# The last tile of every 32 fetched row by row from SyncE and ScalarE, GpSimd gathering 31

### What does this kernel compute?

```python
def _L1_gnn_ref(x, edge_index, edge_attr, msg_w, msg_b, upd_w, upd_b):
    src, dst = edge_index[0], edge_index[1]
    for l in range(3):
        x_i = x[dst]
        x_j = x[src]
        m_in = jnp.concatenate([x_i, x_j, edge_attr], axis=1)   # 64 + 64 + 16 columns
        m = jax.nn.relu(m_in @ msg_w[l] + msg_b[l])
        agg = jax.ops.segment_sum(m, dst, num_segments=12500)
        x = jax.nn.relu(jnp.concatenate([x, agg], axis=1) @ upd_w[l] + upd_b[l])
    return x
```

### Which lines change?

Of every 32 tiles the last (tile 15 of buffer 1, which belongs to half q = 3) is no longer gathered by GpSimd. Its 128 rows are fetched with 128 DMAs of one row each, from row numbers that are loaded from a small list into registers: 64 from SyncE, in two groups of 32, and 64 from ScalarE, eight after each of the copies of pairs 3 to 10. VectorE's add of q = 3 also waits for both sets. SyncE's loads of `idx` and `edge_f` for buffer 0 of the next iteration now stand between its two groups of rows.

```diff
--- before.py
+++ after.py
@@ -53,6 +53,9 @@
 KE = 3 * DE + 3
 WR = 64
 N_WE = 9
+RS = PART // 2
+RG = 16
+ROWS_AT = (3, 4, 5, 6, 7, 8, 9, 10)
 
 
 class Chain:
@@ -81,7 +84,7 @@
     return value if isinstance(value, int) else engine.snap(value)
 
 
-def build(nc, x, src_cols, dst_cols, dst_flat, dst_first, dst_last, edge_t, attn_l, attn_r,
+def build(nc, x, src_cols, src_rows, dst_cols, dst_flat, dst_first, dst_last, edge_t, attn_l, attn_r,
           w_ij, w_e, w_u, b_u, masks, out):
     ds = bass.ds
     ctx = ExitStack()
@@ -116,6 +119,7 @@
         relc = sb("relc", [PART, 2, K])
         idx = sb("idx", [PART, 2, K], I32)
         edge_f = sb("edge_f", [WR, 2, K, PART], BF16)
+        row_idx = sb("row_idx", [1, 2, PART], I32)
         block_row = sb("block_row", [1, TILES + K], I32)
         hot_t = sb("hot_t", [PART, 2, 2, 2 * PART], BF16)
         iota_i = sb("iota_i", [PART, 2 * PART], I32)
@@ -288,6 +292,9 @@
 
         s_rows = [[sem(f"s_rows_{b}{h}") for h in range(2)] for b in range(2)]
         s_edge = [sem(f"s_edge{b}") for b in range(2)]
+        s_rowi = sem("s_rowi")
+        s_rowx = sem("s_rowx")
+        s_rowa = sem("s_rowa")
         s_relc = sem("s_relc")
         s_hot = sem("s_hot")
         s_t = sem("s_t")
@@ -413,22 +420,55 @@
                 sp.wait_ge(s_p3, n * PH + (PH + GU))
                 load_weights(n + 1)
 
+            row_regs = [sp.alloc_register(f"row{k}") for k in range(RG)]
+
             def edge(layer):
-                def load(i, first):
+                for u in range(GU):
+                    sp.wait_ge(s_qt[u], layer * (16 * GI) + 16 * (GI + 1))
+                hold_waits(sp, s_past[4])
+
+                def load(i, g, first, b):
+                    if not first:
+                        for h in range(2):
+                            sp.wait_ge(s_rows[b][h], g * (16 * (H - h * b)))
+                            hold_waits(sp, s_past[4])
+                    sp.dma_start(idx[:, b, :], src_cols[:, ds((i * 2 + b) * K, K)]).then_inc(s_idx[b], 16)
+                    if not first:
+                        sp.wait_ge(s_pre, g * 16 + (8 * b - 8))
+                        hold_waits(sp, s_past[4])
+                    cols = ds((i * 2 + b) * (K * PART), K * PART)
+                    sp.dma_start(edge_f[0:3 * DE, b, :, :].rearrange("p t e -> p (t e)"), e_parts[:, cols]
+                                 ).then_inc(s_edge[b], 16)
+
+                def row_list(i, g, b):
+                    sp.dma_start(row_idx[:, b, :], src_rows[:, ds(i * PART, PART)]).then_inc(s_rowi, 16)
+
+                def some_rows(lo):
+                    for k in range(lo, lo + RS // 2, RG):
+                        at = load_rows(sp, row_regs, row_idx, 1, k)
+                        for j in range(RG):
+                            sp.dma_start(rows[k + j:k + j + 1, 1, K - 1, :], q_table[ds(at[j], 1), :]
+                                         ).then_inc(s_rowx, 16)
+
+                def body(i, first, last):
                     g = held(sp, layer * ITERS + i)
-                    for b in range(2):
-                        if not first:
-                            for h in range(2):
-
-                                sp.wait_ge(s_rows[b][h], g * (16 * H))
-                        sp.dma_start(idx[:, b, :], src_cols[:, ds((i * 2 + b) * K, K)]).then_inc(s_idx[b], 16)
-                        if not first:
-
-                            sp.wait_ge(s_pre, g * 16 + (8 * b - 8))
-                        cols = ds((i * 2 + b) * (K * PART), K * PART)
-                        sp.dma_start(edge_f[0:3 * DE, b, :, :].rearrange("p t e -> p (t e)"), e_parts[:, cols]
-                                     ).then_inc(s_edge[b], 16)
-                iterations(sp, ITERS, load)
+                    load(i, g, first, 1)
+                    if not first:
+                        sp.wait_ge(s_add, g * 4)
+                        hold_waits(sp, s_past[4])
+                    row_list(i, g, 1)
+                    sp.wait_ge(s_rowi, g * 16 + 16)
+                    hold_waits(sp, s_past[4])
+                    some_rows(PART - RS)
+                    if not last:
+                        load(i + 1, held(sp, g + 1), False, 0)
+                    some_rows(PART - RS // 2)
+
+                load(0, held(sp, layer * ITERS), True, 0)
+                body(0, True, False)
+                with sp.Fori(1, ITERS - 1) as i:
+                    body(i, False, False)
+                body(ITERS - 1, False, True)
 
             phases(sp, node, edge)
 
@@ -507,7 +547,7 @@
                                 pool.wait_ge(s_add, held(pool, g * 4 + (2 * b + h - 3)))
                             if h == 0 or not first:
                                 hold_waits(pool, s_past[0])
-                            gather(rows, q_table, b, h * H, h * H + H, s_rows[b][h])
+                            gather(rows, q_table, b, h * H, h * H + H - h * b, s_rows[b][h])
                 iterations(pool, ITERS, gathers)
 
             phases(pool, node, edge)
@@ -516,6 +556,7 @@
         @block.scalar
         def _(act):
             regs = [act.alloc_register(f"tile_block{k}") for k in range(K)]
+            row_regs = regs
             act.wait_ge(s_const, 1)
 
 
@@ -675,6 +716,17 @@
                                 act.wait_ge(s_pre, g16 + (p - 1))
                             nc.scalar.copy(hot_t[:, p % 2, :, :].rearrange("p a b -> p (a b)"), t_bank(p)
                                            ).then_inc(s_tc, 1)
+                            if p in ROWS_AT:
+                                n = ROWS_AT.index(p)
+                                if n == 0:
+                                    act.wait_ge(s_rowi, g * 16 + 16)
+                                    hold_waits(act, s_past[3])
+                                if n % 2 == 0:
+                                    at = load_rows(act, row_regs, row_idx, 1, n * RG // 2)
+                                for j in range(n % 2 * RG // 2, n % 2 * RG // 2 + RG // 2):
+                                    k = n // 2 * RG + j
+                                    act.dma_start(rows[k:k + 1, 1, K - 1, :], q_table[ds(at[j], 1), :]
+                                                  ).then_inc(s_rowa, 16)
                 iterations(act, ITERS, halves)
                 g4 = held(act, layer * (4 * ITERS) + 4 * ITERS)
                 part_hi(g4, -1)
@@ -1310,7 +1362,10 @@
                                 accumulate(g32, q - 2, old, t, t + 1, start=first and q == 2)
                             prepare(q + 1, nxt, t, t + 1)
                         dve.wait_ge(s_pre, g16 + 4 * (q + 1))
-                        dve.wait_ge(s_rows[b][h], g * 128 + 128)
+                        dve.wait_ge(s_rows[b][h], g * (16 * (H - h * b)) + 16 * (H - h * b))
+                        if q == 3:
+                            dve.wait_ge(s_rowx, g * (16 * RS) + 16 * RS)
+                            dve.wait_ge(s_rowa, g * (16 * RS) + 16 * RS)
                         v.tensor_tensor(pre_bank(q), rows[:, b, h * H:h * H + H, :], pre_bank(q), ALU.add
                                         ).then_inc(s_add, 1)
 
@@ -1347,6 +1402,12 @@
     engine.sem_inc(past, 1)
 
 
+def load_rows(engine, regs, row_idx, b, at):
+
+    engine.load(regs, row_idx[0:1, b, at:at + RG])
+    return [engine.snap(r, min_val=0, max_val=N - 1) for r in regs]
+
+
 def load_blocks(engine, regs, block_row, at, n):
 
     engine.load(regs[:n], block_row[0:1, bass.ds(at, n)])
@@ -1381,6 +1442,7 @@
     arrays = {
         "x": np.asarray(x),
         "src_cols": src_p.reshape(TILES, PART).T,
+        "src_rows": src_p.reshape(TILES, PART)[2 * K - 1::2 * K].reshape(1, -1),
         "dst_cols": tiles.T,
         "dst_flat": np.concatenate([np.full(1, -1, dst.dtype), dst_p, np.full(1, -1, dst.dtype)])[None],
         "dst_first": tiles[:, 0][None],
```

### Where does the old version spend its time?

One profiled execution on the slowest core, in us unless ns is written; L12 is line 12 of the kernel. 1 busy time (PEld: TensorE's weight loads), 2 busy tenths in 40 slices (PEclk: granted clock), 3 DMA queues, 4 the chain that ended last, 5 costly groups with the idle time before them and its releaser, 6 DMA issues.

```text
span 9162.4 us, 305438 instructions
## 1 busy us (share of the span) xinstructions
PE 6871.3 (75%) x103650; PEld 5753.5 (63%) x103650; DVE 6386.8 (70%) x24530; ACT 3117.5 (34%) x7253; POOL 6645.8 (73%) x6813
## 2 busy tenths in 40 slices
PE   3444444444388888888888888988888889888897
PEld 2333333343277777777757777777776777777775
DVE  7777777777766676667766667676776666676766
ACT  2343343434233333333333333333333333333333
POOL 5777777777467777777757777777765777777773
PEclk8666666666657666666776666566667675666656
DMA  4222222222111111111111111111111111111111
GB/s 66 39 40 39 39 39 39 40 39 39 37 41 37 36 37 36 36 37 36 37 37 36 36 36 37 36 36 37 36 33 39 37 36 36 37 36 37 36 36 46
DMA packets 423383, 349.00 MB, mean 38 GB/s; under 512 B 243053, under 2 KB 301325, under 8 KB 423055
## 3 DMA queue, kind: packets, MB, share of 16 engines
q0 software_dynamic: 212992, 220.23, 13.6%
q1 hardware_dynamic: 210319, 127.86, 5.4%
HBM read 307.59 MB, written 40.00 MB: 38 GB/s over the span
## 4 chain that ended last, share of the span: by engine, by line
PE 33%; POOL 32%; issue 17%; DVE 10%; ACT 3%; DVEq 2%; DMA 2%; ACTq 0%; POOLq 0%; SPq 0%
POOL rows_raw L456 32%; PE ps L915 11%; PE ps L874 8%; PE ps L911 7%; PE ps L890 4%; ACT hot_t L676 3%; DVE ps L1314 2%; DVEq L1352 2%; DVE shared L1267 1%; DMA rows_raw<-x_ext,idx 1%; DVE agg_raw L1278 1%; DVE shared L1266 1%; PE ps L826 1%; PE ps L812 1%; PE ps L799 1%
## 5 line engine op out<-in xcount | busy, mean ns | idle before, releaser
L456 POOL DMA_INDIRECT rows_raw<-q_table,idx x4992 | 4740.9, 950 | 1549.4 <-issue 1503.8
L1278 DVE TENSOR_TENSOR agg_raw<-agg_raw,ps 128x128 f32 x4992 | 1410.4, 283 | 1471.7 <-PE ps L874 938.1
L915 PE MATMUL ps<-shared,hot_t 128*128 128x64 bf16 x29952 | 2293.5, 228 | 0.0
L456 POOL DMA_INDIRECT rows_raw<-x_ext,idx x1664 | 1818.7, 1093 | 583.7 <-issue 583.7
L911 PE MATMUL ps<-w_e,edge_f 51*128 51x64 bf16 x14976 | 1569.8, 223 | 800.4 <-ACT hot_t L676 793.3
L874 PE MATMUL ps<-shared 128*128 128x64 bf16 x29952 | 1882.1, 230 | 19.2 <-DVE agg_raw L1278 18.1
L915 PEld LDWEIGHTS ps<-shared,hot_t 128*128 128x128 bf16 x29952 | 1562.1, 118 | 387.9
L874 PEld LDWEIGHTS ps<-shared 128*128 128x128 bf16 x29952 | 1704.5, 125 | 21.9 <-DVE agg_raw L1278 21.6
L676 ACT COPY hot_t<-ps 128x512 bf16<-128x512 bf16 x2496 | 1397.5, 590 | 837.7 <-PE ps L890 835.3
L911 PEld LDWEIGHTS ps<-w_e,edge_f 51*128 51x128 bf16 x14976 | 846.2, 108 | 1237.5 <-ACT hot_t L676 876.8
L1267 DVE TENSOR_SCALAR shared<-iota,relc 128x256 bf16<-128x256 bf16 x5016 | 1493.4, 298 | 0.0
(11 more groups left out here) (164 smaller groups left out, 5284.1 us busy)
## 6 DMA issues: line engine op xcount, KB each, us to landing
rows_raw<-q_table,idx POOLq DMA_INDIRECT x4992
edge_f<-e_parts SPq DMA_DIRECT2D x312, 192.0 KB
rows_raw<-x_ext,idx POOLq DMA_INDIRECT x1664
e_parts<-x_t_raw SPq DMA_DIRECT2D x104, 192.0 KB, 2.1
x_t_raw<-in_edge_t SPq DMA_DIRECT2D x104, 128.0 KB
q_table<-shared SPq DMA_DIRECT2D x75, 128.0 KB, 2.0
idx<-in_src_cols SPq DMA_DIRECT2D x416, 8.0 KB
x_ext<-xs_t SPq DMA_DIRECT2D x2, 1617.0 KB, 21.7
```

The lines of the kernel that those rows point to most:

```text
L456: nc.gpsimd.indirect_dma_start(dest[:, b, t, :], None, table, IndirectOffsetOnAxis(ap=idx[:, b, t:t + 1], axis=0)).then_inc(s, 16)
L915: last = nc.tensor.matmul(o, hot_t[:, p % 2, tt, j * PART:(j + 1) * PART], win[:, H * (q % 2) + t, j * PW + s * D:j * PW + (s + 1) * D], s ...
L1278: v.tensor_tensor(a, a, agg_slot(tau)[:, :, 0:D], ALU.add).then_inc(s_acc, 1)
```

### What were the times without the change?

| | us |
|---|---|
| time before, median of 3 runs | 9157.59 (9152.11 to 9160.63) |
| the profiled execution's own time | 9164.23 |
| its span in the profile | 9162.4 |
| TensorE matmul busy | 6871.3 (75%) |
| VectorE busy | 6386.8 (70%) |
| GpSimd busy | 6645.8 (73%) |
| ScalarE busy | 3117.5 (34%) |
| mean granted TensorE clock | 0.652 of full speed |

### Faster or slower?

New time over old: 1.1798, so slower.

The kernel with the change takes 10,809.97 us (median of 4 runs, 10,804.89 to 10,812.96) against 9,159.11 us before (median of 4 runs as well): a ratio of 1.1798, with a 95% interval of 1.178 to 1.1816. It is 1,651 us slower, 10.6 us for each of the 156 iterations.

What follows compares the result with a forecast made beforehand. The loop of TensorE, ScalarE and VectorE was taken as nearly the bound; ScalarE's issues add 4.3 us in two of four halves, 8.6 us an iteration, 1,340 us over 156, less about 100: 10,400 us, between 9,500 and 11,500.

Steps and rivals of the forecast that it cites:

- GpSimd's relief is worth hardly more than 87 us, and not 195: Message layers: one gather less of 32 frees 195 us of GpSimd, but hardly more than the 87 us VectorE waited can be collected.
- 0.33 us for each row on ScalarE, register loads included: ScalarE's single-row DMAs: each issue takes 0.33 us with address arithmetic and register loads, 21 us for 64 rows an iteration.
- ScalarE's 6 operations of 0.59 us in a half come on top of the issues: From an add's end to ScalarE's last copy: 6 operations (3.5 us) plus 24 issues (7.9 us), 11.5 us.
- there is room for 8 issues after the last copy of a half: ScalarE, after a half's last copy: 8 issues fit where it stood idle 4.25 us.
- The forecast's half: Two of four halves: 11.5 us to ScalarE's last copy, about 2.5 us after it, 0.7 us of add: 14.7 us.
- the rest after the last copy: Between ScalarE's last copy and the add in a slowed half: about 2.5 us, an estimate.
- an idler TensorE may be granted more clock and give back about 100 us: The other two halves run as before, or slightly faster with more TensorE clock; about 100 us taken off.
- SyncE's 64 rows take 21 us and fit in its idle time: SyncE's 64 single-row DMAs an iteration take 21 us and fit in its idle time.

### Why was the prediction right in direction and short in size?

The forecast was 10,400 us, between 9,500 and 11,500; the kernel took 10,810 us. That is 1,651 us more than before where 1,243 had been forecast, or 10.6 us an iteration where the forecast had 8.0.

**Main cause.** The change puts 64 DMA issues an iteration on ScalarE, in order with the copies that TensorE needs. An issue takes about 0.35 us of ScalarE's own time and the load of 16 row numbers about 1.1 us more. ScalarE becomes the bound of the two of four halves (8 tiles each, q = 0 to 3) that hold most of them: VectorE's adds, one at the end of each half, lay 10.2 us apart and now end a half of 14.7 us (q = 1) and one of 16.4 us (q = 2). With SyncE's rows taken away and ScalarE's left, the kernel still took 10,858 us; with ScalarE's taken away and SyncE's left, 9,218 us, against 9,165 us before the change on the same chip. With ScalarE's 64 issues spread in fives and sixes over twelve pairs instead of eight after each of eight, it took 9,814 us instead of 10,858.

**That GpSimd's relief is worth hardly more than 87 us, and not 195: right.** The forecast held that the loop of TensorE, ScalarE and VectorE was itself nearly the bound, since the adds had waited only 86.9 us for gathered rows. With 31 gathers and the last tile's rows brought by one plain DMA the kernel gained 47 us (0.5%, interval 0.2 to 0.8%).

**0.33 us for each row on ScalarE, register loads included: too low.** The rows behind it were two single-row issues at fixed addresses, 0.33 us apart. Eight rows took about 2.8 us, and where a register load preceded them 4.3 us (1.1 of load and 3.1 to 3.3 of issues). The three groups between a half's first operation and its last copy take 2.8 + 4.3 + 2.8 = 9.9 us, where the forecast had 7.9.

**That ScalarE's 6 operations of 0.59 us in a half come on top of the issues: too high.** ScalarE's next DMA issue starts about 0.29 us after an operation has started, while that still runs (operation at 6015.52, issue at 6015.81), so about 1.4 us of the 3.5 us overlap. Together ScalarE needs 12.0 us from the half's first operation to the end of its last copy; the forecast had 11.5.

**That there is room for 8 issues after the last copy of a half: this is the step that failed.** Before the change ScalarE stood idle 4.25 us there. But once ScalarE is the last to finish, its last copy ends 1.6 us before the add begins (6011.03 and 6012.60, at the end of q = 1), and the group that follows it, with its load, takes 4.4 us (until 6015.41). Half q = 2 therefore starts 2.2 us late (the add of q = 1 ends at 6013.30, ScalarE's next operation starts at 6015.52). The slack that was to hide these issues was measured in the schedule that they replaced. For q = 1 the delay was 0.7 us. The forecast's half was 14.7 us for both: 1.7 us short for q = 2, or 0.27 ms over 156 iterations. For q = 1 it hit 14.7 by luck: the late start (0.7 us) and ScalarE's 12.0 us instead of 11.5 were missing from it, and the rest after the last copy, put at 2.5 us, was 1.6 us.

**That an idler TensorE may be granted more clock and give back about 100 us: wrong.** The halves q = 3 and q = 0, without issues between most copies, took 20.4 us for two, as before (10.2 each), and the mean granted clock fell, from 0.652 to 0.597. These 0.6 us an iteration did not come. With the 1.7 us of q = 2 and 10.2 instead of 10.4 us for each of the two halves before, this makes 2.7 us, which accounts for the gap between the forecast's 8.0 and the measured 10.6 us an iteration.

**That SyncE's 64 rows take 21 us and fit in its idle time: half right.** At 0.46 us a row its 64 rows take 29 us, not 21. Alone (ScalarE's left out) they cost 100 us over the kernel without single-row DMAs; beside ScalarE's longer iterations no such cost is seen.

The Trainium skill, "Perfetto Trace Analysis", section "DMA Instruction — HWDGE (DVE, Sync)", says that the issuing sequencer is held while descriptors are made and is only afterwards "free for the next instruction". By that, issues on one engine queue up behind each other and ahead of its other work, and the trace agrees: eight in 2.8 us, with the next copy only behind them. The same section says that the block that makes the descriptors is locked for one user at a time; with SyncE issuing rows too, seven of ScalarE's took 2.43 us, and 2.43 us without, so no such loss is seen here.

### What carries over to other kernels?

A DMA issue is an instruction in its engine's stream: price it by the spacing of issues in a timeline, add the register loads, and sum them with the engine's other work between two results that others wait for. Slack read from the old schedule is no place to hide work once the engine becomes the last to finish. When a helper engine seems to set the pace, read how long the consumers really wait for it; that, not its work per item or its share of the chain, bounds what its relief can bring: here, with 31 gathers of 32, GpSimd's share of the chain behind the attention layer fell from 24.2% to 5.2%, and the time by 0.5%.

### What did the runs show of the hardware that was not expected?

TensorE's granted clock was not higher where TensorE idled more. The clock is given as a share of 2.4 GHz, so 0.50 is its lower level of 1.2 GHz. The first fence has windows of the kernel before, the second of the kernel with the change (the same stretch as the first line, then halves q = 1 and q = 2 of one iteration, then q = 3 and q = 0); columns: window, its length, busy time and count of PE, PEld, DVE, ACT and POOL, granted clock, DMA share, GB/s.

```profile
3000.00:5000.00 2000.00, 1726.04 (x26154) 1446.85 (x26152) 1382.98 (x5371) 656.91 (x1212) 1469.28 (x1570) 0.67 0.18 36
5010.56:5020.77 10.21, 9.81 (x145) 8.43 (x144) 6.67 (x29) 3.22 (x6) 7.68 (x9) 0.56 0.20 45
```

```profile
3000.00:5000.00 2000.00, 1468.37 (x21414) 1234.91 (x21412) 1123.64 (x4332) 512.60 (x943) 1153.09 (x1217) 0.58 0.13 29
6050.30:6081.40 31.10, 18.73 (x261) 15.61 (x262) 14.37 (x55) 6.63 (x12) 15.94 (x18) 0.55 0.11 25
6081.40:6101.30 19.90, 17.27 (x280) 14.72 (x279) 14.31 (x56) 6.44 (x12) 12.75 (x14) 0.67 0.14 32
```

In the two halves where ScalarE holds TensorE up (TensorE busy 60%) the clock was 0.55; in the other two (busy 87%) it was 0.67. But the busy share of a half does not tell its clock. Over 38 halves from 6,012.60 us on, the means were 0.50 in q = 2 (busy 62%; the lower level in each of them), 0.56 in q = 3, which follows it (busy 96%), 0.70 in q = 0 (86%) and 0.59 in q = 1 (60%); and the half of the kernel before in the second line had 96% at 0.56.

How long a half takes goes with the clock. Of 49 halves of the kernel before, from 6,007.18 us on, the three at a clock of 0.9 or more took 8.1 to 8.6 us, and the 44 below 0.7 took 9.7 to 10.5 us, 10.2 on average. This suggests that 10.2 us, the pace at which the two loops seemed matched, is TensorE's pace at a clock that is mostly low; no run held the clock fixed to show it.

The kernel with one plain DMA for the last tile shows the same from run to run: its ten runs spread over 1.3%, and the time falls as the granted clock rises, from 9,181.01 us at 0.639 to 9,060.58 us at 0.661 (one run, at 0.664, took 9,073.58 us). What sets the clock from run to run was not tried.
